# Placing the row-maximum pieces by an account of PE and VectorE time, and doing both halves of the value products in one unit

## What was changed

The maximum pieces are now placed by `place_pieces`, in units 1 to 30: it adds up the assumed PE time and VectorE time of all pieces that have fixed places, and puts a maximum in wherever VectorE's account lags behind its share of PE's, at most two per step, three in step 2. The fixed pieces move: `qk` from units 17 and 18 to 14 and 15, `q2` from 21 to 17, `rel` from 24, 26, 28, 30 to 19, 21, 23, 25, `norm` from 10 and 12 to 14 and 16, `proj` from 14 to 16 to 18 to 20, and the last head's turn from unit 0 of the next group to unit 31 of its own. The gather of the sums moves one unit later (units 5 and 9). Both halves of the value products stand one after the other in step 2 of a chunk's second unit, and the copy of their result is cut in halves (units 2 and 3). On the queue of SyncE the loads of `qm` and `km` for the maxima (`place_m`) move from units 0 to 5 to units 27 to 31 of the group before, and saves and loads move to other units.

```diff
@@ -69,49 +69,77 @@
     return out
 
 
+def fixed_work(at):
+
+
+    pe = [PE_STEP if k < 2 else PE_VALUES * len(VALUES_AT.get(u % HPG, ())) for u in range(UNITS) for k in range(3)]
+    dve = [DVE_AT.get((u, k), 0) for u in range(UNITS) for k in range(3)]
+    for n in range(3 * UNITS):
+        for kind, arg in at[n // 3][n % 3]:
+            pe[n] += PE_TIME[kind]
+            dve[n] += DVE_TIME.get((kind, arg), DVE_TIME.get(kind, 0))
+    return pe, dve
+
+
+def place_pieces(at):
+
+
+    rest = max_pieces()
+    pe, dve = fixed_work(at)
+    first, last = 3 * MAX_UNIT, 3 * LAST_MAX + 3
+    own_pe, own_dve = (sum(time[kind] for kind, _ in rest) for time in (PE_TIME, DVE_TIME))
+    rate = (sum(dve[first:last]) + own_dve) / (sum(pe[first:last]) + own_pe)
+    out = [[list(step) for step in unit] for unit in at]
+    t = work = 0.0
+    for n in range(first, last):
+        t, work = t + pe[n], work + dve[n]
+        coming = pe[n + 1] if n + 1 < last else 0
+        room = 2 + (n % 3 == 2)
+        while rest and (rest[0][0] == "turn" or n == last - 1 or room and work + 0.35 < rate * (t + coming)):
+            kind, arg = rest.pop(0)
+            room -= kind == "max"
+            out[n // 3][n % 3].append((kind, arg))
+            t, work = t + PE_TIME[kind], work + DVE_TIME[kind]
+    return out
+
+
 def round_pieces(s):
 
 
     at = [[[], [], []] for _ in range(UNITS)]
-    places = {**V_AT, **QK_AT, **{(10 + 2 * n, 2): ("norm", n) for n in range(2)}}
+    places = {**V_AT, **QK_AT, **{(14 + 2 * n, 2): ("norm", n) for n in range(2)}}
     if s % GPI == 0:
-        places.update({(14 + n, 0): ("proj", n) for n in range(3)})
+        places.update({(18 + n, 1): ("proj", n) for n in range(3)})
     if s % GPI == 1:
-        places.update({(2 + 2 * n, 2): ("xt", n) for n in range(4)})
-        places.update({(10, 1): ("gn", 0), (13, 1): ("gn", 1)})
-    places[0, 1] = ("turn", HPG - 1)
+        places.update({(3 + 2 * n, 2): ("xt", n) for n in range(4)})
+        places.update({(10, 1): ("gn", 0), (12, 1): ("gn", 1)})
+    places[UNITS - 1, 2] = ("turn", HPG - 1)
     for (u, step), piece in places.items():
         at[u][step].append(piece)
-
-    rest = max_pieces()
-    steps = [(u, k, (1 if k < 2 else 1.3 * (u % HPG in (1, 2))) + sum(SHARE[kind] for kind, _ in at[u][k]))
-             for u in range(MAX_UNIT, UNITS) for k in range(3)]
-    total, left = len(rest), sum(weight for _, _, weight in steps)
-    every = total / left
-    due = 0
-    for u, k, weight in steps:
-        due += weight * every
-        while rest and total - len(rest) < due - 0.2:
-            at[u][k].append(rest.pop(0))
-    at[UNITS - 1][2] += rest
-    return at
-
-
-MAX_UNIT = 4
-SUMS_AT, REC_AT = (4, 0), (8, 0)
+    return place_pieces(at)
+
+
+MAX_UNIT, LAST_MAX = 1, 30
+SUMS_AT, REC_AT = (5, 0), (9, 0)
+VALUES_AT = {1: (0, 1)}
+COPY_AT = {2: 0, 3: 1}
+
+PE_STEP, PE_VALUES = 0.24, 1.25
+PE_TIME = {"max": 0.24, "turn": 0.12, "rel": 2.0, "qk": 0.95, "q2": 0, "v": 0.95, "vt": 0.8, "norm": 0.25, "proj": 1.9, "xt": 0.6, "gn": 0.4}
+DVE_TIME = {"max": 0.7, "turn": 0.28, "rel": 0.92, ("qk", 1): 1.4, "q2": 1.9, "vt": 0.85, "norm": 0.7, "proj": 0.7, "xt": 1.4, ("gn", 0): 0.8, ("gn", 1): 1.2}
+DVE_AT = {**{(u, 0): 0.7 for u in COPY_AT}, (7, 0): 0.8}
 
 V_AT = {(1, 2): ("v", 0), (3, 1): ("vt", 0)}
-QK_AT = {(17, 0): ("qk", 0), (18, 0): ("qk", 1), (21, 2): ("q2", 0),
-         (24, 0): ("rel", 0), (26, 0): ("rel", 1), (28, 0): ("rel", 2), (30, 0): ("rel", 3)}
-
-SHARE = {"qk": 0, "v": 1, "q2": 0, "vt": 0, "rel": -1, "turn": 0, "norm": 0, "proj": 0, "xt": -1, "gn": -1}
+QK_AT = {(14, 0): ("qk", 0), (15, 0): ("qk", 1), (17, 2): ("q2", 0),
+         (19, 2): ("rel", 0), (21, 0): ("rel", 1), (23, 0): ("rel", 2), (25, 0): ("rel", 3)}
+
 BODY = [round_pieces(s) for s in range(GPR)]
 
 FIRST_IMAGE = [(0, ("xt", n)) for n in range(4)] + [(0, ("gn", 0)), (0, ("gn", 1))]
 BEFORE_TABLES = len(FIRST_IMAGE) + 2
 FIRST = (FIRST_IMAGE + [(0, piece) for piece in QK_AT.values()]
          + [(0, piece) for piece in V_AT.values()] + [(1, piece) for piece in QK_AT.values()]
-         + [(0, piece) for piece in max_pieces()])
+         + [(0, piece) for piece in max_pieces() + [("turn", HPG - 1)]])
...
@@ -266,14 +294,12 @@
             def load_tab(layer):
                 sp.dma_start(tab[:], w_tab[:, 2 * layer:2 * layer + 2]).then_inc(tab_loaded, 16)
 
-            def place_m(j, half):
-
-                if half == 0:
-                    sp.dma_start(qm[0:HD, j, :].bitcast(F32), qk_a[j:GC:HPG, :]).then_inc(m_placed[j], 16)
-                    sp.dma_start(km[0:HD, j, :].bitcast(F32), qk_a[GC + j:P:HPG, :]).then_inc(m_placed[j], 16)
-                else:
-                    sp.dma_start(qm[M_W:M_W + W, j, :].bitcast(F32), rel_a[0][j:P:HPG, :]).then_inc(m_placed[j], 16)
-                    sp.dma_start(qm[M_H:M_H + H, j, :].bitcast(F32), rel_a[1][j:P:HPG, :]).then_inc(m_placed[j], 16)
+            def place_m(j):
+
+                sp.dma_start(qm[0:HD, j, :].bitcast(F32), qk_a[j:GC:HPG, :]).then_inc(m_placed[j], 16)
+                sp.dma_start(km[0:HD, j, :].bitcast(F32), qk_a[GC + j:P:HPG, :]).then_inc(m_placed[j], 16)
+                sp.dma_start(qm[M_W:M_W + W, j, :].bitcast(F32), rel_a[0][j:P:HPG, :]).then_inc(m_placed[j], 16)
+                sp.dma_start(qm[M_H:M_H + H, j, :].bitcast(F32), rel_a[1][j:P:HPG, :]).then_inc(m_placed[j], 16)
 
             def save_qk(n):
 
...
@@ -353,45 +377,44 @@
             sp.wait_ge(w_saved, 16 * 2)
             for j in range(HPG):
                 place_w(0, j)
-            place_h(0, 0)
-            for j in range(HPG - 1):
+            sp.wait_ge(h_saved, 16 * 2)
+            place_h(0)
+            sp.wait_ge(qkb_ready, 2)
+            for j in range(HPG):
                 place_max(j, 0, FIRST_NO[0, ("turn", j)], 0)
+                place_m(j)
 
             with sp.Fori(0, ROUNDS) as i:
                 for s in range(GPR):
                     group, p = i * GPR + s, (s + 1) % 2
-                    place_max(HPG - 1, s % 2, BODY_NO[s, ("turn", HPG - 1)], i)
-                    place_m(0, 0)
-                    sp.wait_ge(qkb_ready, group + 2)
-                    place_m(0, 1)
                     for u in range(UNITS):
-                        c, j = u // HPG, u % HPG
-                        if u < 22 and u not in (13, 17, 21):
+                        if u in (4, 6, 7, 9, 10, 12, 14, 15, 18, 20, 21):
 
                             sp.wait_ge(scores_ready, i * (GPR * UNITS * 2) + 2 * (s * UNITS + u) + 2)
-                        if u < 2 * (HPG - 1):
-                            place_m(1 + u // 2, u % 2)
-                        if u in (6, 7, 8):
-                            save_qk(u - 6)
+                        if u == 0:
+                            sp.wait_ge(s_placed, 16 * N_S * (group + 1))
+                        if u == 2:
+                            sp.wait_ge(qkb_ready, group + 2)
+                        if u in (0, 2, 4):
+                            save_qk(u // 2)
+                        if u in (6, 7):
+                            save_w(u - 6)
                         if u in (9, 10):
-                            save_w(u - 9)
+                            save_h(p, u - 9)
                         if u == 11:
-                            save_h(p, 0)
-                        if u == 12:
-                            save_h(p, 1)
-                        if u == 13:
                             sp.wait_ge(qk_saved, 16 * N_QK * (group + 2))
-                        if u in (13, 15):
-                            place_k(p, u - 13)
-                        if u in (14, 16):
-                            place_q(p, u - 14)
+                        if u in (11, 14):
+                            place_k(p, 2 * (u == 14))
+                        if u in (12, 15):
+                            place_q(p, 2 * (u == 15))
                         if u == 17:
                             sp.wait_ge(w_saved, 16 * 2 * (group + 2))
-                        if u in (17, 18, 19, 20):
-                            place_w(p, u - 17)
-                        if u == 21:
-                            place_h(p, group + 1)
-                        if u == 22 and s % GPI == 2:
+                        if u in (17, 18, 20, 21):
+                            place_w(p, (17, 18, 20, 21).index(u))
+                        if u == 22:
+                            sp.wait_ge(h_saved, 16 * 2 * (group + 2))
+                            place_h(p)
+                        if u == 24 and s % GPI == 2:
                             read(sp, BODY_NO[s, ("norm", 1)], i)
                             pack()
                         if u == 5 and s in (2, 3, 4):
...
                                 load_wo(1)
-                        for turned in range(HPG - 1):
+                        for turned in range(HPG):
                             if u == PLACE_AT[s][turned]:
```

(53 more changed lines are left out.)

## The program it belongs to

```python
def block(x, qkv_w, qkv_b, proj_w, proj_b, rel_pos_h, rel_pos_w):
    y = group_norm(x, groups=32)                         # over h, w and 6 channels
    q, k, v = heads(y @ qkv_w + qkv_b)                   # (8*12, 1024, 16) each
    attn = (q * 16 ** -0.5) @ k.T                        # (96, 1024, 1024)
    rel_h = einsum('bhwc,hkc->bhwk', q4, Rh)             # Rh = rel_pos_h[i - j + 31]
    rel_w = einsum('bhwc,wkc->bhwk', q4, Rw)
    attn = attn.reshape(96, 32, 32, 32, 32) + rel_h[..., :, None] + rel_w[..., None, :]
    out = softmax(attn.reshape(96, 1024, 1024)) @ v
    return x + merge_heads(out) @ proj_w + proj_b
```

## Where the time went without the edit

| what | value |
|---|---|
| median of 3 runs | 4131.34 us |
| the profiled execution's own time | 4118.12 us |
| its span | 4116.4 us |
| granted TensorE clock, mean | 0.914 of full speed |
| PE busy | 3734.8 us (91%) |
| DVE (VectorE) busy | 2720.2 us (66%) |
| ACT (ScalarE) busy | 1977.5 us (48%) |
| POOL (GpSimd) busy | 404.4 us (10%) |
| chain that ended last | PE 58%, DVE 18%, DMA 11%, issue 6%, ACT 4% |

### Profiler output for the unedited kernel

The page is one execution under the profiler, slowest core; times in us unless marked ns, Lnnn a source line. Parts: engine busy times, 40 slices in busy tenths (PEclk is TensorE's granted clock), DMA queues, the critical chain, the costliest instruction groups (busy, mean ns, idle before and its releaser), DMA issues.

```text
span 4116.4 us, 77932 instructions
## 1 busy us (share of the span) xinstructions
PE 3734.8 (91%) x24531; PEld 1961.5 (48%) x24531; DVE 2720.2 (66%) x4762; ACT 1977.5 (48%) x3423; POOL 404.4 (10%) x195
## 2 busy tenths in 40 slices
PE   3999899989999999999999999999999999999998
PEld 1444445445444454545445454444545444444544
DVE  4766676666667676766667667666676666667665
ACT  0245454554545445544545554445454554545444
POOL 3010011000100010011000100010011001100100
PEclk7799999999999999998989999999898999999998
DMA  4444554355445543544355445444554355345543
GB/s 121 100 115 105 144 126 114 95 135 138 104 110 132 123 121 101 144 122 116 99 131 140 102 116 133 122 114 108 142 129 110 97 148 134 94 121 136 126 103 99
DMA packets 201346, 491.04 MB, mean 119 GB/s; under 512 B 60828, under 2 KB 101812, under 8 KB 191092
## 3 DMA queue, kind: packets, MB, share of 16 engines
q1 hardware_dynamic: 159984, 438.91, 41.7%
q10 hardware_dynamic: 40908, 46.49, 5.1%
HBM read 202.86 MB, written 193.97 MB: 96 GB/s over the span
## 4 chain that ended last, share of the span: by engine, by line
PE 58%; DVE 18%; DMA 11%; issue 6%; ACT 4%; ACTq 2%; SPq 1%; DVEq 0%; POOL 0%; POOLq 0%
PE ps_u L960 14%; PE ps_m L924 13%; DVE mx L701 11%; PE ps_s L950 10%; PE ps_m L916 10%; DMA rsum<-rec_b 4%; PE ps_m L882 4%; DMA qs<-d_h 4%; PE ps_m L979 2%; DVE rel_b L696 2%; ACT rel_a L541 2%; PE ps_m L891 2%; DMA sums<-att 2%; ACT probs L588 1%; PE ps_m L965 1%
## 5 line engine op out<-in xcount | busy, mean ns | idle before, releaser
L588 ACT ACTIVATE probs<-ps_s 128x512 f32<-128x512 f32 x3072 | 1730.8, 597 | 1547.4 <-PE ps_s L950 1023.9
L701 DVE TENSOR_REDUCE mx<-ps_m 128x1 f32<-128x512 f32 x3136 | 1983.6, 681 | 316.6 <-PE ps_m L924 309.0
L924 PE MATMUL ps_m<-km,qm 80*128 80x512 f32 x3136 | 1476.8, 483 | 118.0 <-DVE rel_b L696 57.5
L950 PE MATMUL ps_s<-qs,ks 128*128 128x512 f32 x3072 | 1296.3, 440 | 76.4 <-ACT probs L588 41.7
L924 PEld LDWEIGHTS ps_m<-km,qm 80*128 80x128 f32 x3136 | 621.7, 201 | 995.9 <-DVE mx L701 365.0
L960 PE MATMUL ps_u<-probs,vv 128*32 128x512 f32 x6176 | 901.2, 658 | 26.7 <-DVE att L797 26.2
L950 PEld LDWEIGHTS ps_s<-qs,ks 128*128 128x128 f32 x3072 | 606.0, 202 | 279.4 <-ACT probs L588 120.2
L696 DVE TENSOR_TENSOR rel_b<-ps_m,rel_a 128x512 fp32r<-128x512 f32 x200 | 179.5, 899 | 469.1 <-ACT rel_a L541 469.1
L916 PE MATMUL ps_m<-qx,tab 128*128 128x32 bf16 x9600 | 429.0, 206 | 26.8 <-POOL qx L498 26.6
L916 PEld LDWEIGHTS ps_m<-qx,tab 128*128 128x128 bf16 x9600 | 404.1, 107 | 94.2 <-issue 60.6
L496 POOL TENSOR_TENSOR rel_b<-qk,qx 64x1024 f32<-64x1024 f32 x50 | 121.1, 2423 | 2541.4 <-DVE qx L676 2507.8
(11 more groups left out here) (84 smaller groups left out, 1074.0 us busy)
## 6 DMA issues: line engine op xcount, KB each, us to landing
qm<-rel_a SPq DMA_DIRECT2D x392, 128.0 KB, 4.1
qs<-d_w SPq DMA_DIRECT2D x196, 256.0 KB
qs<-d_h ACTq DMA_DIRECT2D x1344, 32.0 KB
ks<-d_k SPq DMA_DIRECT2D x98, 384.0 KB
qs<-d_q SPq DMA_DIRECT2D x98, 384.0 KB
d_q<-qk_a SPq DMA_DIRECT2D x98, 256.0 KB, 4.4
d_k<-qk_a SPq DMA_DIRECT2D x98, 256.0 KB, 5.1
d_w<-rel_a SPq DMA_DIRECT2D x49, 512.0 KB, 5.1
```

Of the source, the lines that this page charges most:

```text
L588: nc.scalar.activation(probs[:, unit % RING, HALF * step:HALF * step + HALF], ps_s[n % BANKS][:], ACT.Exp).then_inc(exp_done, 1)
L701: nc.vector.tensor_reduce(mx[:, j, n // 2, n % 2:n % 2 + 1], bank[no % BANKS][:], AX.X, ALU.max).then_inc(free[no % BANKS], 1)
L924: nc.tensor.matmul(dst[:], qm[0:M_ROWS, j, P * (n // 2):P * (n // 2) + P], km[0:M_ROWS, j, HALF * (n % 2):HALF * (n % 2) + HALF], start=Tr ...
L950: nc.tensor.matmul(ps_s[n % BANKS][:], ks[p][:, j, P * c:P * c + P], qs[p][:, j, cols], start=True, stop=True).then_inc(scores_ready, 1)
```

## Timing with the edit

The kernel now needs 5.6% more time.

The changed kernel takes 4361.19 us (median of 4 runs, 4339.82 to 4363.52); the kernel before, in the same comparison, 4124.23 us. The ratio is 1.0558, with a 95% interval from 1.0514 to 1.0602: 5.6% slower, 237 us.

What follows compares the result with a forecast made beforehand. TensorE, busy 91%, was taken to bound the loop; 77 us from waits, less 25 for joined value products, plus 10 from clock, made about 60 us of gain, from 4131 to 4070 us, range 3975 to 4160.

Steps and rivals of the forecast that it cites:

- gain only there: TensorE in the loop: busy 91% of the span, no product removed, so gains come only from short waits and clock.
- The waits for the reciprocals: PE before `norm`: 36.2 us in 19 waits should go with the earlier gather, some 42 us over the whole loop.
- The wait for the negated maxima: Last turn, close behind the last maxima: 28.5 us in 34 waits, most to go with a unit between, 25 us or so.
- The wait for the relative tails: Around the four `rel` pieces: 48.7 us stays about as it is, 10 us of gain counted.
- All moves of fixed pieces and transfers together: Sum of three wait gains in the loop (reciprocals 42, negated maximum 25, relative tails 10 us): 77 us.
- Joining the value products: Value blocks of 2.3 us: ScalarE runs dry, the `probs` wait of 36.7 us may grow by 20 to 30 us.
- The prediction's strongest case against itself: Waits for `probs` and a bank at each of 384 value blocks, 0.35 us each, 134 us; about 4190 us; no separate chance.
- more maxima between those products may close such holes: Stretches with relative products: added maxima may fill PE's holes, but low-clock stretches may remain; 10 us of clock gain.
- The two stretches that this was read from: Profile stretches behind the clock term: one with relative products granted 0.50, another with PE busy 4.63 of 8 us.
- had them keep their distance: The four `rel` pieces stay about two units apart, so the wait for relative tails stays about as it is.

## Review

### Why the prediction was wrong

The forecast was 4070 us, a gain of 60 us; the kernel took 4361.19 us, a loss of 237 us.

The main cause is the placement of the row-maximum pieces by the account. With the maxima spread evenly and all else of the change kept, the kernel took 4076.18 us instead of 4361.19, 285 us less. Where the value products were split again as well, even spreading was worth 333 us (3975.24 us against 4308.73).

Most of this cost stands where the account crowds maxima beside the relative products: it put 13 to 16 of a group's 64 maximum pieces into units 19 to 22, where even spreading puts 8. Against even spreading, units 19 to 23 take 7.3 us more per group, units 24 to 31 2.0 us more, and the units ahead of them 3.9 us less. With only the crowd thinned to 8 the kernel took 4222.73 us: 138 us of the 285 came back, 5.1 us per group of it in units 19 to 23. With even maxima and the crowd alone put in, units 19 to 23 grew by 6.6 us per group and the kernel took 4382.61 us. That number is no second proof of the whole, as more than half of its loss stands in units 12 to 18, where the changed kernel lost nothing; the cause of that part is not shown. The other half of the 285 us, what the account's placement costs outside the crowd, was not taken apart further either.

How the crowd costs is seen in the changed kernel's trace, here in a group whose unit 19 has two maxima and unit 20 three. TensorE's instructions (start us, length, engine, line, operation, count, idle before and its releaser), then VectorE's:

```profile
2460.00 2.91 PE L946 MATMUL ps_m<-qx,tab 128*128 128x32 bf16 x48 [1.41 <-POOL qx L526]
2462.72 1.20 PE L980 MATMUL ps_s<-qs,ks 128*128 128x512 f32 x2
2463.72 1.05 PE L954 MATMUL ps_m<-km,qm 80*128 80x512 f32 x2
2465.57 0.80 PE L954 MATMUL ps_m<-km,qm 80*128 80x512 f32 x1 [0.79 <-DVE rel_b L724]
...
2464.42 1.09 DVE L724 TENSOR_TENSOR rel_b<-ps_m,rel_a 128x512 fp32r<-128x512 f32 x1 [4.74 <-ACT rel_a L569]
2465.40 1.89 DVE L729 TENSOR_REDUCE mx<-ps_m 128x1 f32<-128x512 f32 x3
```

TensorE first waits 1.41 us for the operand of the relative product. This wait belongs to the account's placement, but not to the crowd: with the crowd thinned out it was still 36.8 us over most of the kernel, with the crowd put into even maxima it was gone. The product holds a bank until ScalarE and then VectorE have read it, and VectorE, which takes its pieces in program order, idles 4.74 us ahead of it (3.39 us at this place with even maxima). So the next maxima find only two free banks; the third waits 0.79 us, and VectorE then works off three in a row. Over most of the kernel (500 to 3900 us) such waits of a maximum for the relative tails come to 1.0 us with even maxima, to 49.6 us with the crowd put into them, and to 39.9 us (500 to 4100 us) in the changed kernel. The same place with even maxima has one maximum there, and the second relative product follows behind it:

```profile
2317.95 2.91 PE L943 MATMUL ps_m<-qx,tab 128*128 128x32 bf16 x48 [0.18 <-DVE mx L726]
2320.67 1.04 PE L977 MATMUL ps_s<-qs,ks 128*128 128x512 f32 x2
2321.51 0.63 PE L951 MATMUL ps_m<-km,qm 80*128 80x512 f32 x1
2321.93 0.63 PE L977 MATMUL ps_s<-qs,ks 128*128 128x512 f32 x1
2322.36 1.35 PE L943 MATMUL ps_m<-qx,tab 128*128 128x32 bf16 x20
```

From the first relative product to the second it takes 6.9 us in the one and 4.4 us in the other. The clock stands at half for part of both (granted 0.64 and 0.83 on average), and over a group for 13.8 us of units 19 to 23 with the account's maxima and for 6.3 us with even ones. Half of that difference is 3.7 us of the 7.3 us by which these units are longer; the added products (five to eight, 0.24 us each, the spacing of one at full clock in the chain that ended last) and about 2.5 us more of idle time make the rest. Over the whole kernel half-clock time rose by 307 us against before, and TensorE's busy time by 150 us. The Trainium skill, page "TensorE: Matmul & The Clock Gate", section "Terms", gives the penalty of throttled time at half rate as half of it; by that the estimate is 154 us, and this trace agrees. It agrees less well elsewhere: with the value products joined in the kernel before, half-clock time rose by 276 us, so that the estimate is 138 us, and busy time by 91 us. The same page of the Trainium skill, section "A second HAM failure mode: psum-queue depth-cycling", tells of a kernel in which TensorE idles briefly and often while it goes round its PSUM banks, and the clock swings between its two levels; the traces here show the swing and the bank waits in the same units (in the changed kernel 13.8 us of half clock per group in units 19 to 23, and in all groups together 52.5 us of waits for the relative tails in unit 20). What they don't show is the low clock caused by the bank waits alone, since each run moved work and waits together.

The steps of the prediction one by one:

- That TensorE bounds the loop and that no product is taken away was right. That the change could therefore "gain only there", in short waits and clock, left open how much it could lose there: with the same products TensorE's busy time rose by 150 us, with 307 us more at half clock, and its idle time by 72 us.
- The waits for the reciprocals were forecast to go, 42 us. They went. The wait for the negated maxima was forecast to fall by 25 us and did not: 31.9 us in 42 waits over 3600 us, once a group, where it was 28.5 us in 34 waits over 3400 us. It only moved with the turn, from unit 0 to unit 31. The wait for the relative tails stayed near its size in the maxima (39.9 us for 48.7) but came up anew ahead of the turns (29.6 us).
- All moves of fixed pieces and transfers together were put at 77 us, all of it in waits. Alone, with even maxima and split value products, they brought 151 us. TensorE's idle time fell by 73 us, about what was forecast, though in other parts: the wait for the relative tails ahead of the maxima went from 48.7 to 1.0 us, where 10 us had been counted, the wait for the negated maximum stayed (25.6 us for 28.5), and that for maxima to be read grew from 31.1 to 67.7 us. The clock had been given nothing here, and half-clock time fell from 708 to 2 x 0.070 x 3982.5 = 558 us, busy time by 61 us. So the sum of the waits is near by luck; its parts are not.
- Joining the value products was put at 20 to 30 us in waits for the exponentials. That wait did not grow (27.8 us for 36.7), yet joining cost 101 us with maxima spread for it, 188 us in the kernel before, and 52 us with the account's maxima. The prediction's strongest case against itself, waits for the exponentials and for a bank at every value block, had put it at 134 us, which lies inside these. With this one edit on the kernel before, the waits for a bank that VectorE had still to read rose from 108 to 208 us, nearly all of the 110 us that TensorE stood idle longer, and half-clock time rose from 708 to 984 us. So the kind of wait was the step that failed in this term: the banks, and not the exponentials.
- The step that failed and decided the outcome: the placement by the account was given no cost, and "more maxima between those products may close such holes" was counted as 10 us of gain. The measured cost of the placement is 285 us. The two stretches that this was read from differ: the one at half clock (granted 0.50) has TensorE busy for 8.00 of 8 us and no hole to fill, and the one with holes (busy 4.63 of 8 us) was granted 0.88. Eight pieces added beside the relative products lengthened units 19 to 23 by 6.6 us per group and gave back 3.9 us where they had been taken. The first and second relative product also came nearer to each other, from two units apart to one and a third, where the forecast had them keep their distance; with even maxima the wait behind the first was gone all the same.

### What to carry to other kernels

An account of average engine times puts the side work where the bound engine is "long" and the other one "short". In this kernel that was just where a long piece holds a shared buffer and the in-order engine behind it. Don't take a stretch with a low granted clock for free room: look first whether the engine is idle in it. Spread evenly first, and put an account against even spreading in a run of its own. When a change bundles moves, run each without the others: here a gain of 151 us lay hidden under losses of 101 and 285 us.

### What the runs showed of the hardware

- The clock turns on small moves. Eight of 64 pieces moved from units 2 to 12 into units 19 to 22 raised half-clock time from 684 to 1175 us (2 x 0.134 x 4383.2). About half of the rise came in units 12 to 18 (3.4 to 8.5 us per group), where nothing had been added. Ahead of them TensorE had run units 6 to 8, 10 and 11 with at most one maximum each, and had waited 76.5 us in unit 12 over the whole trace for a transfer on ScalarE's queue. Which of these brings the clock down is not shown.
- A transfer that was in time can come late when the work ahead of it gets shorter. With joined value products the scores' wait for the relative rows, from 500 to 3900 us, was 3.7 us where units 0 to 11 took 27.1 us per group, 37.5 us where they took 23.9 and 62.3 us where they took 23.2. Their length isn't all of it: with the value products split and again 23.9 us per group it was 9.6 us.
- Over the kernels run here time goes roughly with half-clock time: 3982.5 us of span with 558 us of it, 4073.5 with 684, 4317.7 with 984, 4338.1 with 1015, 4383.2 with 1175. It isn't the whole: the changed kernel with split value products has 1032 us of it in 4299.3 us, more than two kernels that are slower, and the thinned kernel has 735 us of it, about as much as the kernel before (708), and is 2.3% slower.
